# Moving four small steps of a fused decoder layer between VectorE, ScalarE and GpSimd

## The diff under test

GpSimd instead of VectorE clips dt's exponential and normalises x2, with its waits placed ahead of the slot's scan input. ScalarE instead of VectorE takes the values out of their bank, as a plain copy: the weights of a softmax sum to one, so the value bias times `w_o` is added once to the output bias (two turns, two products, one copy and one addition in the first tile). The attention output of a sequence is written to four parts of one bank and copied by one ScalarE instruction instead of four. The maximum over x2 stands one slot later, so an attention has 43 pieces instead of 41.

```diff
-                       (bv[:, :], bv_d.partition_broadcast(P)), (bo[:, :], bo_d.partition_broadcast(P))]
+                       (x2[:, 0, :], bv_d.partition_broadcast(P)), (bo[:, :], bo_d.partition_broadcast(P))]
...
-        ATT_PIECES = 41
+        ATT_PIECES = 43
+        BIAS_TURNED, BIAS_SPREAD, BIAS_FULL, BIAS_ADDED = 4, 6, 8, 11
...
-        PT_FULL, PT_COPY, VALUES, OT_COPY = (18, 19, 25, 26), (19, 20, 26, 27), (20, 21, 27, 28), (21, 22, 28, 29)
-        OQ, ON, ONT, ONT_COPY, WO, RES2, RS2, X2 = 30, 31, 32, 33, 34, 35, 36, 40
+        PT_FULL, PT_COPY, VALUES, OT_COPY = (18, 19, 25, 26), (19, 20, 26, 27), (20, 21, 27, 28), 29
+        OQ, ON, ONT, ONT_COPY, WO, RES2, RS2, X2, X2_MAX = 30, 31, 32, 33, 34, 35, 36, 39, 41
 # GpSimd
+            def dt_clip():
+                nc.gpsimd.tensor_scalar(e2[:, :], e2[:, :], BIG, 0.0, ALU.min, ALU.max).then_inc(dt_cut, 1)
...
+            def before_x2(a, b):
+                i = B * a.t + b
+                if b >= 2:
+                    pool.wait_ge(x2_stored[b % 2], 16 * (2 * a.t + b // 2))
+                else:
+                    pool.wait_ge(x2_stored[b % 2], 16 * (2 * a.t))
+                if b >= 2 or not is_first(a):
+                    pool.wait_ge(mx_done, i - 1)
+                pool.wait_ge(ln_rs[1], i + 1)
+
+            def x2_rows(b):
+                nc.gpsimd.tensor_scalar(x2[:, b % 2, :], r2[:, b % 2, :], mv[1][:, 0:1], rs[1][:, :],
+                                        ALU.subtract, ALU.mult).then_inc(x2_done, 1)
+
             def step(t, has_next, has_prev, has_tail):
                 for p in range(SLOTS):
+                    pieces = att_pieces(t, p, has_prev, has_tail)
+                    dt_at = dt_piece(p)
+                    if dt_at and dt_at[2] and not has_next:
+                        dt_at = None
+
+                    for a, b, piece in pieces:
+                        if piece == X2:
+                            before_x2(a, b)
+                    if dt_at and dt_at[1] == 3:
+                        pool.wait_ge(dt_exp, C * (t.next() if dt_at[2] else t).t + dt_at[0] + 1)
                     at = ahead(t, p, has_next, LEAD)
                     if at:
                         drive(*at, first=not has_prev and at[0] is t)
+                    if dt_at and dt_at[1] == 3:
+                        dt_clip()
+                    for a, b, piece in pieces:
+                        if piece == X2:
+                            x2_rows(b)
...
 # ScalarE
+            def values(t, b):
+                act.wait_ge(v_full, B * t.t + b + 1)
+                nc.scalar.copy(Va[:, t.slot, b, :, 0:DH], V_BANK[b][:, 0:DM].rearrange("p (h d) -> p h d", h=H))\
+                    .then_inc(v_copied, 1)
...
-            def ot_copy(i, g):
-                act.wait_ge(ot_full, NG * i + g + 1)
-                nc.scalar.copy(OTs[:, g, :], ob[:, 0:L]).then_inc(ot_copied, 1)
+            def ot_copy(i):
+                act.wait_ge(ot_full, i + 1)
+                nc.scalar.copy(OTs[:, :, :], ob[:, :].rearrange("p (g l) -> p g l", g=NG)).then_inc(ot_copied, 1)
...
 # VectorE
-                if piece == 3:
-                    dve.wait_ge(dt_exp, j + 1)
-                    nc.vector.tensor_scalar(e2[:, :], e2[:, :], BIG, 0.0, ALU.min, ALU.max).then_inc(dt_cut, 1)
...
-                nc.vector.tensor_tensor(Va[:, t.slot, b, :, 0:DH], V_BANK[b][:, 0:DM].rearrange("p (h d) -> p h d", h=H),
-                                        bv[:, :].rearrange("p (h d) -> p h d", h=H), ALU.add).then_inc(v_copied, 1)
+            def spread_value_bias():
+                dve.wait_ge(bias_turned, 1)
+                nc.vector.tensor_copy(x2[:, 1, :], ab[:, 0:DM]).then_inc(bias_spread, 1)
+
+            def add_value_bias():
+                dve.wait_ge(bias_full, 1)
+                nc.vector.tensor_tensor(bo[:, :], bo[:, :], ab[:, 0:DM], ALU.add).then_inc(bias_spread, 1)
...
+                    if b or not is_first(a):
+                        dve.wait_ge(x2_done, i)
                     norm(1, r2[:, b % 2, :])
-                if n == X2:
...
-                    normed(1, i, x2[:, b % 2, :], r2[:, b % 2, :], x2_done)
+                if n == X2_MAX:
                     dve.wait_ge(x2_done, i + 1)
                     nc.vector.tensor_reduce(mxs[:, b:b + 1], x2[:, b % 2, :], AX.X, ALU.max).then_inc(mx_done, 1)
 # TensorE
                 if g == 0:
                     pe.wait_ge(v_copied, i + 1)
                     value_bank_of_sequence_free(a, b, i, t, has_next)
-                else:
-                    pe.wait_ge(ot_copied, NG * i + g)
                 pe.wait_ge(pt_copied, NG * i + g + 1)
                 for h in range(HG):
-                    ins = mm(ob[CT * h:CT * h + VW, 0:L], Va[:, a.slot, b, HG * g + h, :], PT[:, g % 2, h, :],
-                             start=True, stop=True)
-                ins.then_inc(ot_full, 1)
+                    ins = mm(ob[CT * h:CT * h + VW, g * L:g * L + L], Va[:, a.slot, b, HG * g + h, :],
+                             PT[:, g % 2, h, :], start=True, stop=True)
+                if g == NG - 1:
+                    ins.then_inc(ot_full, 1)
...
-                    pe.wait_ge(ot_copied, NG * i + NG)
+                    pe.wait_ge(ot_copied, i + 1)
...
+            def turn_value_bias():
+                pe.wait_ge(res_copied, C)
+                for k in range(KM):
+                    ins = nc.tensor.transpose(ab[:, k * P:k * P + P], x2[:, 0, k * P:k * P + P], identf[:, :])
+                ins.then_inc(bias_turned, 1)
+
+            def project_value_bias():
+                pe.wait_ge(bias_spread, 1)
+                for k in range(KM):
+                    ins = mm(ab[:, 0:DM], x2[:, 1, k * P:k * P + P], w_att[:, 3, k, :], start=k == 0, stop=k == KM - 1)
+                ins.then_inc(bias_full, 1)
```

More of the change, by code:

```diff
@@ L68, in decoder_layer @@
         bk = sb("bk", [P, KM])
-        bv = sb("bv", [P, DM])
         bo = sb("bo", [P, DM])
@@ L205, in decoder_layer @@
         consts_v = sem("consts_v")
+        bias_turned = sem("bias_turned")
+        bias_spread = sem("bias_spread")
+        bias_full = sem("bias_full")
         consts_a = sem("consts_a")
@@ L657, in x1_bias @@
                 i = B * a.t + b
+                if b == 0 and is_first(a):
+                    pool.wait_ge(bias_spread, 2)
                 if b >= 2 or not is_first(a):
@@ L667, in step @@
                         drive(*at, first=not has_prev and at[0] is t)
+                    if dt_at and dt_at[1] == 3:
[3 more added lines that the diff above has]
+                            x2_rows(b)
                     if has_next and p in SILU:
                         silu(t.next(), SILU.index(p), has_prev)
-                    at = dt_piece(p)
-                    if at and at[1] == DT_X[at[0]] and (has_next or not at[2]):
-                        dt_x(t.next() if at[2] else t, at[0])
+                    if dt_at and dt_at[1] == DT_X[dt_at[0]]:
+                        dt_x(t.next() if dt_at[2] else t, dt_at[0])
                     c, n = divmod(p, NS)
@@ L675, in step @@
                         add_pair(t, c, n // 2 - 1)
-                    for a, b, piece in att_pieces(t, p, has_prev, has_tail):
+                    for a, b, piece in pieces:
                         if piece == X1_BIAS:
@@ L683, in _ @@
                     silu(FIRST, chunk, False)
+            pool.wait_ge(dt_exp, 1)
+            dt_clip()
             dt_x(FIRST, 0)
@@ L861, in attention @@
                         pt_copy(i, g)
-                    if n == OT_COPY[g]:
-                        ot_copy(i, g)
+                if n == OT_COPY:
+                    ot_copy(i)
                 if n == ONT_COPY:
@@ L892, in step @@
                             sigmoid_out(t.next(), SIGMOID_OUT.index(p))
+                    if p - 1 in V_AT:
+                        values(t, V_AT.index(p - 1))
                     if p - 1 in K_AT:
@@ L1064, in dt_stage @@
                                                    ALU.add, ALU.max).then_inc(dt_done, 1)
-            def values(t, b):
-                dve.wait_ge(v_full, B * t.t + b + 1)
-                nc.vector.tensor_tensor(Va[:, t.slot, b, :, 0:DH], V_BANK[b][:, 0:DM].rearrange("p (h d) -> p h d", h=H),
-                                        bv[:, :].rearrange("p (h d) -> p h d", h=H), ALU.add).then_inc(v_copied, 1)
+            def spread_value_bias():
[4 more added lines that the diff above has]
+                nc.vector.tensor_tensor(bo[:, :], bo[:, :], ab[:, 0:DM], ALU.add).then_inc(bias_spread, 1)
             def scan(t, c, n, has_prev):
@@ L1126, in attention @@
                     dve.wait_ge(r2_done, i + 1)
+                    if b or not is_first(a):
+                        dve.wait_ge(x2_done, i)
                     norm(1, r2[:, b % 2, :])
-                if n == X2:
-                    if b >= 2:
-                        dve.wait_ge(x2_stored[b % 2], 16 * (2 * a.t + b // 2))
-                    else:
```

(18 more changed lines are left out.)

## The program it belongs to

```python
x_and_res = x @ W_in.T;  x_ssm, res = split(x_and_res)
x_ssm = silu(conv(x_ssm) + b_conv)
dt = softplus(x_ssm @ W_dt.T + b_dt)                  # 512 channels
h = exp(dt * A) * h + dt * B * x_ssm                  # per token, 16 states
y = (h.sum(-1) + D * x_ssm) * silu(res);  x = layernorm(x + y @ W_out.T)      # x1
q, k, v = x @ w_q + b_q, ctx @ w_k + b_k, ctx @ w_v + b_v
attn = softmax(where(causal, q @ k.T / 4, -1e9))
x = layernorm(x + (attn @ v) @ w_o + b_o)             # x2
s = max(x) / 255 ...                                  # feed-forward on quantised x2
```

## Baseline

| | |
|---|---|
| time, median of 3 runs | 1299.52 us (1296.85 to 1299.71) |
| the profiled execution's own time | 1310.26 us |
| its span | 1308.4 us |
| TensorE busy | 1104.1 us (84%) |
| VectorE busy | 1070.4 us (82%) |
| ScalarE busy | 911.2 us (70%) |
| GpSimd busy | 851.6 us (65%) |
| granted TensorE clock, mean | 0.95 |
| chain that ended last | TensorE 37%, VectorE 19%, issue 13%, ScalarE 11%, GpSimd 8% |

### Its profile

One profiled execution on the slowest core, in us unless ns is written; L12 is line 12 of the kernel. 1 busy time (PEld: TensorE's weight loads), 2 busy tenths in 40 slices (PEclk: granted clock), 3 DMA queues, 4 the chain that ended last, 5 costly groups with the idle time before them and its releaser, 6 DMA issues.

```text
span 1308.4 us, 22101 instructions
## 1 busy us (share of the span) xinstructions
PE 1104.1 (84%) x6882; PEld 722.5 (55%) x6882; DVE 1070.4 (82%) x1485; ACT 911.2 (70%) x1998; POOL 851.6 (65%) x664
## 2 busy tenths in 40 slices
PE   5587789899989998899899989998988887758785
PEld 2354466566656665566566666666666654434353
DVE  4599799889998998699979997999797965336798
ACT  4467468777877787578867876787676754546685
POOL 2689888867886788578777877787776710002264
PEclk9789799999999999999999989999998998977898
DMA  6300300050005000500040004000400131000012
GB/s 187 146 1 1 147 24 5 9 187 9 10 10 186 10 9 9 189 10 10 9 170 26 10 9 169 10 9 9 170 11 9 66 104 45 29 25 1 0 49 81
DMA packets 50375, 70.91 MB, mean 54 GB/s; under 512 B 13008, under 2 KB 41040, under 8 KB 46160
## 3 DMA queue, kind: packets, MB, share of 16 engines
q1 hardware_dynamic: 50256, 69.47, 15.3%
HBM read 56.58 MB, written 8.65 MB: 50 GB/s over the span
## 4 chain that ended last, share of the span: by engine, by line
PE 37%; DVE 19%; issue 13%; ACT 11%; POOL 8%; DVEq 1%; POOLq 0%; ACTq 0%
DVE he L1079 8%; PE banks L1400 7%; POOL u L649 6%; PE banks L1408 6%; ACT banks L807 3%; PE banks L1450 3%; ACT Pr L831 3%; PE banks L1480 3%; PE banks L1384 2%; DVE nmax L1113 2%; PE banks L1521 2%; PE banks L1504 2%; PE banks L1549 2%; PE banks L1474 2%; PE banks L1331 2%
## 5 line engine op out<-in xcount | busy, mean ns | idle before, releaser
L649 POOL TENSOR_TENSOR u<-v,Bb 128x512 f32<-128x512 f32 x512 | 660.9, 1304 | 207.8 <-DVE he L1079 193.1
L1079 DVE TENSOR_TENSOR_SCAN he<-banks,u 128x512 f32<-128x512 f32 x512 | 609.6, 1210 | 26.3 <-ACT banks L807 11.9
L807 ACT ACTIVATE banks<-dt,A 128x508 f32<-128x508 f32 x512 | 354.1, 697 | 114.1 <-DVE he L1079 107.1
L1408 PEld LDWEIGHTS banks<-identf,he 128*128 128x128 f32 x2048 | 234.8, 142 | 91.8 <-issue 63.8
L1408 PE MATMUL banks<-identf,he 128*128 128x128 f32 x2048 | 267.1, 277 | 19.2 <-DVE he L1079 15.5
L831 ACT ACTIVATE Pr<-banks,nmax 128x128 f32<-128x128 f32 x512 | 146.1, 376 | 69.5 <-DVE nmax L1113 69.5
L1400 PE MATMUL banks<-xg,w_dt 128*128 128x512 f32 x256 | 123.2, 626 | 20.6 <-POOL xg L633 9.2
L837 ACT COPY PT<-banks 128x512 f32<-128x512 f32 x128 | 75.7, 592 | 34.9 <-PE banks L1480 34.8
L633 POOL TENSOR_TENSOR xg<-zz,sg 128x1024 f32<-128x1024 f32 x32 | 75.4, 2356 | 36.4 <-ACT sg L767 25.6
L1113 DVE TENSOR_REDUCE nmax<-banks 128x8 f32<-128x1024 f32 x64 | 78.0, 1219 | 18.7 <-PE banks L1474 17.7
L1323 PE MATMUL banks<-xT,w_in 128*128 128x512 f32 x128 | 67.8, 655 | 27.9 <-DVE dt L1063 14.4
(11 more groups left out here) (149 smaller groups left out, 1648.1 us busy)
## 6 DMA issues: line engine op xcount, KB each, us to landing
Bb<-b_rows SPq DMA_DIRECT2D x32, 1024.0 KB, 6.7
KB<-kT SPq DMA_DIRECT2D x512, 8.0 KB, 1.8
xT<-in_xT SPq DMA_DIRECT2D x8, 512.0 KB, 3.7
ctxT<-in_ctxT SPq DMA_DIRECT2D x8, 512.0 KB, 6.6
xres<-in_x SPq DMA_DIRECT2D x8, 512.0 KB, 7.1
x_rows<-x SPq DMA_DIRECT2D x32, 128.0 KB, 1.9
Bb<-x_rows SPq DMA_DIRECT2D x8, 512.0 KB, 7.1
xg<-in_w SPq DMA_DIRECT2D x2, 1024.0 KB, 7.1
```

Source lines behind the costliest of these rows:

```text
L649: nc.gpsimd.tensor_tensor(u[:, n % 4, :], v[:, c % 2, :], Bb[:, n, :], ALU.mult).then_inc(u_done, 1)
L807: nc.scalar.activation(dA[n % 2][:, :].rearrange("p (b l) -> p b l", b=B)[:, :, 1:], dt[:, c % 2, :].rearrange("p (b l) -> p b l", b=B)[:, ...
L1079: nc.vector.tensor_tensor_scan(he[:, n % 8, :], dA[n % 2][:, :], u[:, n % 4, :], 0.0, ALU.mult, ALU.add)\
L1408: ins = mm(ysum[:, b * L:b * L + L], he[:, state, b * L:b * L + L], identf[:, :], is_transpose=True, start=False, stop=last and b == B - 1)
```

## Forecast, written ahead of the run

No single engine was taken to bound the kernel: VectorE's savings shorten a scan step only as far as TensorE allows. Half of 54 us shed, 27 us, with ScalarE about even and GpSimd hidden, gave 1272 us, range 1244 to 1298.

## Measured

The edit saved 1.7% of the run time.

The changed kernel takes 1275.56 us (median of 4 runs, 1274.23 to 1278.68); the kernel before took 1298.39 us in runs beside it. The ratio is 0.9828, 95% interval 0.9804 to 0.9852: 1.7% or 23 us less. The profiled execution took 1274.23 us, its span is 1272.4 us. That of before was one of its kernel's longer ones, so its span is 36 us more where the medians differ by 23.

What follows compares the result with a forecast made beforehand.

Steps and rivals of the forecast that it cites:

- Half of the 54 us of VectorE's work is gained, 27 us.: VectorE sheds clip, x2 and biased values, 54 us over 32 sequences; as TensorE is rarely idle, half counts: 27 us.
- TensorE also loses three of four waits on that copy; I put them inside the 27 us.: At ScalarE's copy of the attention output: TensorE's lost waits were given no gain beyond the 27 us.
- That VectorE sheds the clip, 8.6 us of work and 8.0 of waits in 600 us.: Clip of dt's exponential, moved to GpSimd: VectorE loses 8.6 us busy and 8.0 waiting between 300 and 900 us.
- The way to the slower side: Values' waits move to ScalarE, later clip holds the front bank: 34 us lost against 27 gained, 1307 us; slower: chance 0.09.
- the 19.0 us of waits that VectorE shed with the two steps: VectorE's waits at the clip (8.0 us) and the biased values (11.0) between 300 and 900 us, for 18 sequences.
- That GpSimd takes the clip and x2 for at most 2.0 us a sequence, hidden behind its lead of three steps.: GpSimd gains 2.0 us a sequence, 37 us in the stretch beside 147 idle; inputs made three steps ahead should hide it.
- its bound of 733 ns: GpSimd's two-input work at 256 columns costs 733 ns (1311 at 512), taken as the bound for x2.

## Review

### Why the prediction was right in total, and wrong in its terms

The forecast was 1272 us, in a range of 1244 to 1298; 1275.56 was measured. **The main cause of the 23 us is two gains of about equal size that add: work taken off VectorE, and waits of TensorE that are gone.** With only the single copy of the attention output (and the value bias folded) the kernel took 0.9906 of the time before, 12 us less (1289.21 us; 8 to 17 by its interval). With only the three moves off VectorE it took 0.9902, 13 us less (1288.66 us; 9 to 16).

- *"Half of the 54 us of VectorE's work is gained, 27 us."* The term was too large. The three moves together brought 13 us. In the scan's own stretch, from the first scan to the last, undoing all of them cost 23.2 us, near the half of 54 that was forecast; but by the profiled executions 4.9 us go again at the end (below), and 4.8 more elsewhere: 0.7 ahead of the first scan, 3.1 between the last scan and the running maximum, 1.0 in the quantised part. The granted clock between the last scan and the running maximum was 0.85 in the changed kernel and 0.88 with the moves undone; whether the change or the execution is the reason is left open.
- *"TensorE also loses three of four waits on that copy; I put them inside the 27 us."* This is the step that failed. It was a gain of its own, 12 us by itself. Before the change TensorE wrote each quarter of the output into the same columns and waited until ScalarE had copied the quarter before; four parts of one bank need no such wait. The waits for those copies, 16.3 us over the whole kernel, are gone with the single copy alone as well as in the changed kernel. With it alone 8 us come back in later steps: 2.8 as a wait for the one copy, and 5.3 ahead of later scores, where TensorE waits for the values to leave their bank. The 8 us that this leaves are the low end of the 8 to 17 measured; what made the rest was not traced. With the waits put back and the moves kept, the scan's stretch grew by 13.1 us. With TensorE free of them but ScalarE again making four copies, the kernel took 1273.64 us, so it is the waits and not ScalarE's time. The two errors, one term too large and one left out, cancelled; that 1272 lies so near 1275.56 is luck.
- *That VectorE sheds the clip, 8.6 us of work and 8.0 of waits in 600 us.* It did, and that bought nothing that could be measured: with the clip back on VectorE the kernel took 1274.76 us, ratio 0.9799 (0.9774 to 0.9825). For the most part the clip ran where VectorE had to wait in any case. At one place of each tile VectorE, with the clip on it, waits 1.98 us for the exponential, clips for 0.43 us and waits 0.15 us for the scan's next decay; with the clip on GpSimd it waits 2.56 us for that decay, which is the same. ScalarE makes the decay late in both kernels, because it had waited 2.85 us for TensorE a little earlier. Four such places make 9.6 of the 12.5 us by which the scan's waits for decays differ (28.7 us, and 16.2 with the clip back), against 15.9 us of work and waits shed. The 3.4 us left over are less than these runs can tell from nothing.
- *The way to the slower side, that the waits for the values move to ScalarE, which is only one decay ahead of the scan,* did not come about in that form. ScalarE's copy of the values has no idle time in front of it (0.0 us), where VectorE's had 11.0. What stands there now is a wait of the scan of 1.48 us a tile for the decay behind that copy, in place of 2.0 us a tile in which VectorE waits for the products when the copy is put back on it. The scan then waits 22.4 us for decays in place of 28.7. The clip's 12.5 and the values' 6.3 us make up 18.8 of the 22.2 us by which these waits grew over the kernel before: about as much as the 19.0 us of waits that VectorE shed with the two steps. So those waits came back under another name.
- *That GpSimd takes the clip and x2 for at most 2.0 us a sequence, hidden behind its lead of three steps.* The sum held (616 and 1224 ns, 1.84 us), by luck: x2 cost far more than its bound of 733 ns and the clip far less than 1311. In the scan's stretch it was hidden, mostly: by the traces, moving x2 shortened that stretch by 14.0 us. It was not hidden at the end. There x2 of the last sequence is GpSimd's last instruction ahead of its maximum over the partitions, and 5.0 us pass between that maximum's input and its start; with x2 on VectorE it was 0.1. This is 4.9 us of the moves' gain given back, on the one path that the whole quantised part waits for.

### What to carry to other kernels

Price a wait that a change removes from the engine with the least idle time as a term of its own: 16.3 us of TensorE's waits, about 8 of which came back in later steps, were worth 12 us, about as much as 54 us of work taken off VectorE. Before a step is counted as shed, look at what its engine would do in that time without it: the clip ran mostly while VectorE had to wait for a decay in any case, and moving it bought nothing that could be measured. Before an engine gets new last work in front of a rare instruction, look at whether an idle stretch had been hiding a start cost there.

### What the runs showed of the hardware that was not expected

- GpSimd's one-input instruction with two scalars taken from memory (x2, 256 columns) cost 1224 ns, and the one with two constants (the clip, 512 columns) 616 ns: four times as much per column. The two also differ in their operations (subtract and multiply, minimum and maximum), so which difference costs is not shown. The same x2 on VectorE was 799 ns.
- GpSimd's maximum over the partitions started 5.6 to 5.8 us after GpSimd's previous instruction in each of the five traces where that came just before it, and 0.1 us behind its input in the three where GpSimd had been idle for 28 us or more.
- VectorE's clip of the sigmoid (1024 columns, in place) slowed from 787 to 977 ns on average with x2 and the clip on GpSimd; it was 917 ns with only the clip back on VectorE and 772 ns with only x2 back.
